# One recommendation model on one core: smaller dense transfers, the x part of a layer at another place, and one gather of 104 issued row by row by SyncE

### What is the reference?

```python
x = relu(dense_x @ bot_w0.T + bot_b0)          # 13 -> 512
x = relu(x @ bot_w1.T + bot_b1)                # 512 -> 256
x = relu(x @ bot_w2.T + bot_b2)                # 256 -> 128
ly = vmap(lambda W, idx: W[idx])(emb_W, lS_i)  # 26 tables of 12500 rows
T = concatenate([x[:, None, :], transpose(ly, (1, 0, 2))], axis=1)
Z = einsum('bid,bjd->bij', T, T)
R = concatenate([x, Z[:, _LI, _LJ]], axis=1)   # 128 + 351
z = relu(R @ top_w0.T + top_b0)                # 479 -> 1024
z = relu(z @ top_w1.T + top_b1)                # 1024 -> 1024
p = sigmoid(z @ top_w2.T + top_b2)             # 1024 -> 1
```

### What was edited?

Four things change. The dense input and the first bottom weights come as four transfers of 13 partitions each, two on SyncE's queue and two on ScalarE's, where one transfer of 128 partitions with padding stood; one warm-up matmul before them is dropped. The x part of the first top layer (L394) moves from before the arranging matmuls (L405) to behind them, and HELD changes to suit. GpSimd leaves out the shared gather of the last pair of blocks. SyncE does it: its 128 indices are loaded as one row of one partition, behind all other loads of SyncE's queue; VectorE clamps them and adds the table's base, between the bottom network and the copies of the first block; then SyncE reads each index into a register and issues a transfer of one row of 512 bytes. TensorE waits for all 128 in block 14, where that column is used.

```diff
+BY_SP = PAIRS * GP - 1
...
-HELD = (3, 5, 6, 7, 8)
-
-
-def program(nc, idx, bot_first, bot_biases, bot_rest, top_w0x_t, top_w0z_t, top_w1_t, top_rest, emb, out):
+HELD = (2, 4, 6, 7, 8)
+HELD_LAST = (3, 4, 6, 7, 8)
...
             sp.dma_start(idx_raw[:, :], idx).then_inc(idx_in, 16)
-            sp.dma_start(bot_a[:, :], bot_first).then_inc(bot0_in, 16)
+            for i in range(C0 // 2):
+                sp.dma_start(bot_a[i * Q:i * Q + DENSE, :], bot_first[i]).then_inc(bot0_in, 16)
             sp.dma_start(w0x[:, :], top_w0x_t).then_inc(w0x_in, 16)
             sp.dma_start(w0z.rearrange("p c n -> p (c n)"), top_w0z_t).then_inc(w0z_in, 16)
...
                     .then_inc(w1_in[i], 16)
             sp.dma_start(rest[:, :], top_rest).then_inc(rest_in, 16)
+            sp.dma_start(sp_raw[:, :], idx_row).then_inc(sp_in, 16)
+            sp.wait_ge(sp_step, 4)
+            for p in range(P):
+                row = sp.value_load(sp_all[0:1, p:p + 1], min_val=0, max_val=TABLES * ROWS - 1)
+                sp.dma_start(rows[p:p + 1, BY_SP, :], emb[bass.ds(row, 1), :]).then_inc(sp_rows, 16)
...
                     for c in cols_of(m, h):
+                        if c == BY_SP:
+                            continue
                         nc.gpsimd.indirect_dma_start(rows[:, c, :], None, emb,
                                                      bass.IndirectOffsetOnAxis(idx_all[:, c:c + 1], 0))\
                             .then_inc(row_in[2 * m + h], 16)
...
+            for i in range(C0 // 2, C0):
+                act.dma_start(bot_a[i * Q:i * Q + DENSE, :], bot_first[i]).then_inc(bot0_in, 16)
             act.dma_start(bot_b[:, :], bot_biases).then_inc(bot1_in, 16)
             act.dma_start(bot_c[:, :], bot_rest).then_inc(bot2_in, 16)
...
             dve.wait_ge(bot_mm, C0 + C1)
             relu_bias(bx1[:, 1, :], l1[1][:, :], bb1[:, 1:2])
+            dve.wait_ge(sp_in, 16)
+            nc.vector.tensor_scalar(sp_neg[:, :], sp_raw[:, :], 0, ROWS, ALU.is_lt, ALU.mult).then_inc(sp_step, 1)
+            dve.wait_ge(sp_step, 1)
+            nc.vector.scalar_tensor_tensor(sp_raw[:, :], sp_raw[:, :], -ROWS, sp_neg[:, :], ALU.max, ALU.add).then_inc(sp_step, 1)
+            dve.wait_ge(sp_step, 2)
+            for t in range(REST):
+                half = slice(t * 2 * Q, (t + 1) * 2 * Q)
+                nc.vector.tensor_scalar(sp_all[:, half], sp_raw[:, half], ROWS - 1, (FULL * S + t) * ROWS, ALU.min, ALU.add)\
+                    .then_inc(sp_step, 1)
             dve.wait_ge(consts, 1)
             nc.vector.tensor_tensor(fold2[:, :], ident[:, 0:2 * Q], ident[:, 2 * Q:4 * Q], ALU.add).then_inc(fold_step, 1)
...
             def embeddings(m, h):
                 cols = cols_of(m, h)
-                pe.wait_ge(row_in[2 * m + h], 16 * len(cols))
+                pe.wait_ge(row_in[2 * m + h], 16 * (len(cols) - (BY_SP in cols)))
+                if BY_SP in cols:
+                    pe.wait_ge(sp_rows, 16 * P)
...
-            warm_up(2)
-            pe.wait_ge(bot0_in, 16)
+            warm_up(1)
+            pe.wait_ge(bot0_in, 16 * C0)
...
+                held = HELD_LAST if m == BLOCKS - 1 else HELD
                 embeddings(m, 1)
-                layer1(m - 1, HELD[0], HELD[1])
+                layer1(m - 1, held[0], held[1])
...
-                if m == 0:
-                    pe.wait_ge(w0x_in, 16)
-                else:
-                    pe.wait_ge(h0_act, m)
-                for j in range(S):
-                    nc.tensor.matmul(l0[j * Q:(j + 1) * Q, 0:NJ], x_t[:, m * Q:(m + 1) * Q],
-                                     w0x[:, j * NJ:(j + 1) * NJ], start=True, stop=False)
-                layer1(m - 1, HELD[1], HELD[2])
+                layer1(m - 1, held[1], held[2])
 
                 pe.wait_ge(z_act, m + 1)
                 if m == 0:
@@ -405,7 +428,14 @@
                     last = nc.tensor.matmul(out_a[:, :, at:at + end - first], zs[:, FC * k:FC * (k + 1), :],
                                             ident_s[:, :, first:end], start=True, stop=True)
                 last.then_inc(ra_mm, 1)
-                layer1(m - 1, HELD[2], HELD[3])
+                if m == 0:
+                    pe.wait_ge(w0x_in, 16)
+                else:
+                    pe.wait_ge(h0_act, m)
+                for j in range(S):
+                    nc.tensor.matmul(l0[j * Q:(j + 1) * Q, 0:NJ], x_t[:, m * Q:(m + 1) * Q],
+                                     w0x[:, j * NJ:(j + 1) * NJ], start=True, stop=False)
+                layer1(m - 1, held[2], held[3])
 
                 if m == 0:
                     pe.wait_ge(w0z_in, 16)
@@ -415,10 +445,10 @@
                         last = nc.tensor.matmul(l0[j * Q:(j + 1) * Q, 0:NJ], r[:, c, :, :],
                                                 w0z[:, c, j * NJ:(j + 1) * NJ], start=False, stop=(c == FC - 1))
                 last.then_inc(l0_mm, 1)
-                layer1(m - 1, HELD[3], HELD[4])
+                layer1(m - 1, held[3], held[4])
                 if m < BLOCKS - 1:
                     embeddings(m + 1, 0)
-                    layer1(m, 0, HELD[0])
+                    layer1(m, 0, (HELD_LAST if m == BLOCKS - 2 else HELD)[0])
...
-    bot_first = np.zeros((C0, Q, B + P), w0.dtype)
-    bot_first[:, 0:DENSE, 0:B] = get("r_dense_x").T
-    bot_first[:, 0:DENSE, B:] = get("L0_rec_bot_w0").reshape(C0, P, DENSE).transpose(0, 2, 1)
+    dense = np.broadcast_to(get("r_dense_x").T, (C0, DENSE, B))
+    bot_first = np.concatenate([dense, get("L0_rec_bot_w0").reshape(C0, P, DENSE).transpose(0, 2, 1)], axis=2)
     arrays = {
+        "idx_row": np.ascontiguousarray(rest[:, PAIRS - 1, 0].reshape(1, P)),
         "idx": np.ascontiguousarray(np.concatenate([full, rest], axis=2).reshape(P, PAIRS * GP)),
-        "bot_first": bot_first.reshape(P, B + P),
+        "bot_first": bot_first,
```

More of the change, by code:

```diff
@@ L39, with program @@
 W1_DMAS = 4
-HELD = (3, 5, 6, 7, 8)
-def program(nc, idx, bot_first, bot_biases, bot_rest, top_w0x_t, top_w0z_t, top_w1_t, top_rest, emb, out):
+HELD = (2, 4, 6, 7, 8)
+HELD_LAST = (3, 4, 6, 7, 8)
+def program(nc, idx, idx_row, bot_first, bot_biases, bot_rest, top_w0x_t, top_w0z_t, top_w1_t, top_rest, emb, out):
     with ExitStack() as ctx:
@@ L59, in program @@
         idx_base = sb("idx_base", [P, PAIRS * GP], I32)
+        sp_raw = sb("sp_raw", [1, P], I32)
+        sp_neg = sb("sp_neg", [1, P], I32)
+        sp_all = sb("sp_all", [1, P], I32)
         ident = sb("ident", [P, P])
@@ L97, in program @@
         idx_in = sem("idx_in")
+        sp_in = sem("sp_in")
+        sp_step = sem("sp_step")
+        sp_rows = sem("sp_rows")
         bot0_in = sem("bot0_in")
```

### What does the profiler show before the change?

One profiled execution on the slowest core, in us unless ns is written; L12 is line 12 of the kernel. 1 busy time (PEld: TensorE's weight loads), 2 busy tenths in 40 slices (PEclk: granted clock), 3 DMA queues, 4 the chain that ended last, 5 costly groups with the idle time before them and its releaser, 6 DMA issues.

```text
span 151.2 us, 6564 instructions
## 1 busy us (share of the span) xinstructions
PE 142.0 (94%) x3020; PEld 75.8 (50%) x3020; DVE 38.3 (25%) x125; ACT 29.7 (20%) x56; POOL 100.8 (67%) x118
## 2 busy tenths in 40 slices
PE   6799977899999999999999999999999999999981
PEld 3133444555556555555565555555655564556450
DVE  3140040204140413132313231323132221404122
ACT  3030131212121212121212121212221112121200
POOL 6777777777777777777777777777777777720000
PEclk9999999999999999999999999999999999999998
DMA  4999995222222222222222212221222222210000
GB/s 89 429 402 399 399 398 193 54 56 56 56 52 56 56 56 54 56 56 56 52 56 56 52 56 60 55 62 53 62 52 59 55 55 53 60 40 0 4 4 1
DMA packets 4971, 14.84 MB, mean 98 GB/s; under 512 B 2128, under 2 KB 2128, under 8 KB 4304
## 3 DMA queue, kind: packets, MB, share of 16 engines
q0 software_dynamic: 3328, 6.82, 17.9%
q1 hardware_dynamic: 1328, 6.94, 11.9%
q10 hardware_dynamic: 288, 0.66, 1.2%
HBM read 14.41 MB, written 0.00 MB: 95 GB/s over the span
## 4 chain that ended last, share of the span: by engine, by line
PE 89%; DMA 3%; ACT 2%; DVE 2%; issue 2%; SPq 0%; DVEq 0%; ACTq 0%
PE l L341 39%; PE l L415 16%; PE em L327 10%; PE zb L385 7%; PE l L362 6%; PE l L394 4%; DMA bot_a<-in_bot_first 3%; PE rr L405 3%; ACT zs L234 1%; PE zb L355 1%; PE em L348 1%; PE zb L368 1%; DVE r L309 1%; DVE h_t L314 1%; DVE h L288 0%
## 5 line engine op out<-in xcount | busy, mean ns | idle before, releaser
L199 POOL DMA_INDIRECT rows<-in_emb,idx_all x104 | 98.3, 945 | 31.9 <-issue 31.4
L341 PE MATMUL l<-w,h_t 128*32 128x256 f32 x1024 | 71.0, 383 | 0.9 <-DVE h_t L314 0.9
L341 PEld LDWEIGHTS l<-w,h_t 128*32 128x32 f32 x1024 | 29.6, 109 | 20.1 <-DVE h_t L314 4.5
L415 PE MATMUL l<-w0z,r 128*32 128x256 f32 x384 | 24.0, 383 | 1.0 <-DVE r L309 0.6
L234 ACT ACTIVATE zs<-zb 128x208 f32<-128x208 f32 x16 | 8.9, 554 | 47.9 <-PE zb L385 47.9
L327 PE MATMUL em<-ident,rows 128*128 128x128 f32 x104 | 18.3, 289 | 0.0
L415 PEld LDWEIGHTS l<-w0z,r 128*32 128x32 f32 x384 | 11.0, 109 | 13.7 <-DVE r L309 7.6
L327 PEld LDWEIGHTS em<-ident,rows 128*128 128x128 f32 x104 | 10.9, 140 | 13.4 <-issue 13.4
L314 DVE STREAM_TRANSPOSE h_t<-h 128x256 f32<-128x256 f32 x16 | 7.1, 445 | 32.7 <-PE l L341 28.6
L385 PEld LDWEIGHTS zb<-vecs 128*32 128x32 f32 x1024 | 12.2, 110 | 5.4 <-issue 3.6
L309 DVE STREAM_TRANSPOSE r<-rr 128x128 f32<-128x128 f32 x16 | 5.1, 317 | 38.1 <-PE rr L405 38.1
(11 more groups left out here) (46 smaller groups left out, 39.8 us busy)
## 6 DMA issues: line engine op xcount, KB each, us to landing
w<-in_top_w_t SPq DMA_DIRECT2D x4, 1024.0 KB, 14.8
rows<-in_emb,idx_all POOLq DMA_INDIRECT x104, 3.5
w0z<-in_top_w0z_t SPq DMA_DIRECT2D x1, 1536.0 KB, 9.9
bot_c<-in_bot_rest ACTq DMA_DIRECT2D x1, 640.0 KB, 5.3
w0x<-in_top_w0x_t SPq DMA_DIRECT2D x1, 512.0 KB, 6.0
bot_a<-in_bot_first SPq DMA_DIRECT2D x1, 320.0 KB, 5.0
rest<-in_top_rest SPq DMA_DIRECT2D x1, 256.5 KB, 19.8
idx_raw<-in_idx SPq DMA_DIRECT2D x1, 52.0 KB, 1.9
```

Source lines behind the costliest of these rows:

```text
L199: nc.gpsimd.indirect_dma_start(rows[:, c, :], None, emb, bass.IndirectOffsetOnAxis(idx_all[:, c:c + 1], 0))\
L341: last = nc.tensor.matmul(l1[m % 2][n * Q:(n + 1) * Q, 0:NJ], h0_t[m % 2][:, at, :], w1[:, at, n * NJ:(n + 1) * NJ], start=(at == 0), stop ...
L415: last = nc.tensor.matmul(l0[j * Q:(j + 1) * Q, 0:NJ], r[:, c, :, :], w0z[:, c, j * NJ:(j + 1) * NJ], start=False, stop=(c == FC - 1))
```

### How fast was the old version?

| | before |
|---|---|
| time, median of 3 runs | 152.28 us |
| time of the profiled execution | 153.39 us |
| its span | 151.2 us |
| PE (TensorE) busy | 142.0 us, 94% |
| POOL (GpSimd) busy | 100.8 us, 67% |
| DVE (VectorE) busy | 38.3 us, 25% |
| ACT (ScalarE) busy | 29.7 us, 20% |
| DMA busy share, by slices of 3.8 us | 9 or more tenths in slices 1 to 5, then 5, 5 and 2 |
| 128x512 matmul of the second bottom layer (L362) | first ones about 0.85 us apart, later ones 0.43 us |
| gathers | 945 ns each on GpSimd, one every 1.25 us, the last issued at 132.78 us |

### What was expected?

The prediction took TensorE to set the time (94% busy, 89% of the chain). It summed 152.3 + 4.1 (index-row wait) + 1.5 (slow restart) - 3.4 (blocks) = 154.5 us, range 148 to 166.

### Faster or slower?

New time over old: 1.394, so slower.

The changed kernel takes 213.14 us (median of 4 runs, 211.88 to 213.37) against 152.17 us before: a ratio of 1.394, 95% interval 1.383 to 1.405. It is 61 us slower. Where one kernel was run several times, ratios and ranges here use the runs within 1.5% of its fastest.

What follows compares the result with a forecast made beforehand.

Steps and rivals of the forecast that it cites:

- the one on SyncE's rows: SyncE's 128 single rows must be in by about 130 to 134 us, leaving 0.82 us each; not counted in the sum.
- The rival that the prediction named: SyncE's row loop: load as long as issue, 1.14 us together, rows end at 172, kernel near 193 us; chance 1 in 7.
- The index row holds VectorE up and delays the first pair products by 4.1 us: Start: VectorE waits for the index row, expected at about 24.3 us; first pair products at about 26.2 instead of 22.13 us.
- TensorE restarts slowly after it, plus 1.5 us: After about 7 us idle at the start, TensorE may take 0.85 instead of 0.43 us per large matmul: plus 1.5 us.
- The smaller dense transfers bring the first bottom matmul forward by 1.8 us: Start: smaller transfers and one warm-up matmul less bring the first bottom matmul, at 6.25 us before, about 1.8 us forward.
- the rival of a faster kernel: Index row lands by 15 us, no stall; start gains 1.8, blocks 3.4: 147.1 us; faster by over 1% got 0.27.
- The moved x part saves 3.4 us over the blocks: Blocks: transposed products get 0.9 us of cover instead of 0.43, saving about half of 0.46 us over 15 blocks.
- The gather that GpSimd loses is worth nothing while TensorE is behind it: Blocks: relieving GpSimd of one gather gains nothing while TensorE is behind GpSimd; no time counted.

### Why was the prediction wrong?

The forecast was 154.5 us, at most 166; the time is 213.1 us. The direction was right.

The step that failed is the one on SyncE's rows. The prediction worked out that 128 rows have to be in by 130 to 134 us, which from 26 us leaves 0.82 us for each, and then counted nothing for them in its sum, leaving the price of a register load open. The price of a row is the main cause of the result. SyncE takes 1.26 us for each row, so its 128 rows go on until 186.7 us, and TensorE, which stands before block 14 at 136.05 us, waits 51.9 us for them. The runs show it from three sides. With the loop started 19.4 us earlier the span fell by 19.8 us, to 191.7, one for one. With fixed addresses in place of register loads 128 transfers of the same size were issued in 0.30 us each, and the kernel took 162.87 us. With one register load for every eight indices, and the other steps kept, a row took 0.78 us, just inside the 0.82, and the kernel took 162.38 us.

The rival that the prediction named had the mechanism: if the load costs as much as the issue, 1.14 us together, the kernel ends near 193 us. It got a chance of 1 in 7, and was itself too low. That it came within 0.12 us of the price of a row is in part luck. It took 0.57 us for each of two instructions, where the load measured 0.48 us and the issue 0.27. It left out four more: the bounds arithmetic, the assert and two register steps add 0.24 us, and 0.28 us lie between the records. The Trainium skill (DMA: Bandwidth & Descriptors, Latency and other measured facts) puts the floor of such a load at about 600 ns; here it took 0.43 to 0.66 us, 0.48 in the median, so the median lies below that floor. Worked out from that page's figure, with the 0.57 us that one issue took before, a row is estimated at 1.17 us, above the 0.82.

The other terms, point by point. "First-layer stretch" means the 24 matmuls of the first top layer on the products, once in each block:

- The index row holds VectorE up and delays the first pair products by 4.1 us: right in kind and nearly in size. In the changed kernel they came at 27.01 us against 22.13 before, plus 4.9; most of the rest is that the row landed at 24.99 us and not at the 24.3 expected. With the index row kept and the loop taken out they came at 26.92 us, without the index row at 21.94.
- TensorE restarts slowly after it, plus 1.5 us: the mechanism was right. In the changed kernel the granted clock was 0.50 from 27 to 33 us, 0.96 from 33 to 35 us and 1.00 after that. From the first pair products to the first-layer stretch of the next block it took 12.3 us (27.01 to 39.32), where the kernel without index row and loop took 10.1 (21.94 to 32.02) and the one with the index row alone 11.3 (26.92 to 38.25): plus 2.2 and plus 1.3. Start wait and slow stretch together made 5.1 us of span between the kernels without and with the index row, both without the loop, against 5.6 in the forecast (4.1 and 1.5), though the forecast counted these from the kernel before.
- The smaller dense transfers bring the first bottom matmul forward by 1.8 us. The sum did not count this, as the index row came later anyway; only the rival of a faster kernel did. The matmul came 2.6 us earlier in the changed kernel, so this step held, but as a gain of the start it failed. With all gathers on GpSimd and no index row it came 2.3 us earlier, but the first pair products only 0.2 us, since the second bottom layer took 9.79 us instead of 8.61 and waited 0.74 us for its weights.
- The moved x part saves 3.4 us over the blocks: right for six of them, not for the rest. Before, the distances of first-layer stretches ranged from 7.49 to 8.01 us, 7.79 in the mean. In the changed kernel six in a row were 7.48 to 7.63 us, 1.3 us less in all than before. The next six, up to 8.8 us, were 0.9 us more in all, with two pauses of TensorE, 0.63 and 0.45 us, that have no releaser in the profile. With all gathers on GpSimd and no index row TensorE had gained 3.0 us by 92 us and kept 0.55 of them at 141 us, with blocks 8.16 us apart where GpSimd needs 8.12 for its gathers; that kernel showed no difference to the one before (ratio 1.000, 0.994 to 1.007). With the index row back, TensorE ran later behind the same gathers, and the same six blocks took 2.2 us less (46.7 against 48.9). So GpSimd's rate is the likely cause of most of that loss, but the waits for rows that the profile names sum to 0.74 us only, and the rest is argued.
- The gather that GpSimd loses is worth nothing while TensorE is behind it: not tested by itself. Without index row and loop TensorE twice waited for a gather, so there it was no longer clearly behind.

What stays open: with the loop made short in either way the kernel took 162.4 and 162.9 us, some 5 us of span more than the kernel with the same start and no loop on SyncE (155.8). Both were run once, and the executions of the kernel without the loop lay between 157.63 and 160.33 us, so up to 2.7 us of it may be spread between runs. The traces place it: by the first-layer stretch of block 7, at 87.1 us in both, they were 3.8 us behind the kernel without the loop (83.25), while the changed kernel with its full loop was 1.2 us behind (84.45). TensorE's pauses without a releaser are a part of it. No run took this apart.

So the 60.3 us of span add up in three parts. TensorE asks for the column of block 14 at 136.05 instead of 130.35 us, 5.7 us later: the first pair products start 4.9 us later, the way to the next block's first-layer stretch takes 1.6 us more (12.31 against 10.67), and 0.8 us is gained from there on. It waits 51.9 us. And from the end of the wait it takes 23.6 us (187.94 to 211.5) instead of 20.9 (130.35 to 151.2), 2.7 us more, at a granted clock of 0.65 in the stretch from 188 to 196 us.

### What carries over to other kernels?

Before a gather is handed to an engine's instruction list, multiply the price of one row by the rows: here 128 times 1.26 us, where GpSimd issues the same 128 rows in one instruction every 1.25 us. If rows must come by addresses in registers, read several indices with one load (50.9 us of span here), and load them ahead of the large transfers of the queue (19.8 us), so that neither the loop nor the engine that prepares the indices starts late; the two together were not run. And a gain on the busiest engine may be worth only the slack of the next one: compare both rates per block first.

### What did the runs show of the hardware?

- A register load from SBUF on SyncE took 0.48 us for one value and 0.78 us for eight (medians), while an issue with a fixed address went at 0.30 us a row.
- The time per row through registers, 1.26 us, was nearly the same in the quiet part and, with the loop started early, beside transfers at 400 GB/s (the mean from 7 to 24 us): 13 rows took 15.50 and 15.71 us.
- After TensorE had been idle for 7 and for 52 us its granted clock was below 1.00 in the stretch after it, as these stages of the changed kernel show (start:end us, length, busy us and instructions of PE, PEld, DVE, ACT and POOL, granted clock, DMA share, GB/s). 1.00 is the level of 2.4 GHz and 0.5 that of 1.2 GHz; 0.76 and 0.65 are means of stretches that held both. Read in stretches of 2 us, the clock was 0.50 from 27 to 33 us and again from 188 to 192 us, and 1.00 from 35 and from 194 us on.

```profile
27.00:40.00 13.00, 11.83 (x286) 6.93 (x290) 1.50 (x4) 2.12 (x4) 9.95 (x11) 0.76 0.24 59
40.00:84.00 44.00, 43.99 (x1103) 25.65 (x1099) 12.42 (x42) 9.44 (x18) 33.14 (x36) 1.00 0.24 56
...
188.00:196.00 8.00, 8.00 (x167) 4.85 (x167) 1.07 (x4) 0.58 (x2) 0.00 (x0) 0.65 0.02 4
```
